# A gated FFN moved into the attention's slots, and transposes moved from DMA to TensorE and VectorE

## What was changed

`bit_ffn`, `keys_and_values` and `queries_and_value_steps` turn their operands with TensorE transposes and ScalarE copies from PSUM instead of DMA transposes. In the attention VectorE transposes each unit's exp bytes as 32-bit words in blocks of 32x32, and a store to DRAM and a load from it move the blocks. `gated_ffn` is gone: its products run in f32 within `attention_and_ffn`, for groups of four row tiles, at most one up product per half slot from slot 86 on, and its weights stream from DRAM through four SBUF slots. There is one slot per unit, 256, and 86 more, written out without loops. The bias of the projection is added a stage earlier, half of X rests in DRAM, and the sigmoid is taken as a tanh.

```diff
@@ bit_ffn, TensorE and ScalarE (keys: 16 bf16 transposes a tile; queries: 4)
-                    sp.dma_start_transpose(HT[:, i], HQ[:, i]).then_inc(ht_in[i], 16)
+                    for c in range(HC):
+                        ins = nc.tensor.transpose(pHT[:, c, :], HQ[:, i, c * P:(c + 1) * P], ident[:])
+                    ins.then_inc(h_turned, 1)
...
+                    nc.scalar.copy(HT[:, i], pHT[:]).then_inc(ht, 1)
@@ bit_ffn, GpSimd: the second FFN's weights, by ScalarE before
+            for k in range(SLICES):
+                whole = raw[:, k, :]
+                nc.gpsimd.tensor_scalar(whole, whole, winv[:, k:k + 1], ROUND, ALU.mult, ALU.add).then_inc(wshifted, 1)
...
+                nc.gpsimd.tensor_scalar(whole, whole, -ROUND, -1.0, ALU.add, ALU.max).then_inc(wfloored, 1)
...
+                nc.gpsimd.tensor_scalar(whole, whole, 1.0, None, ALU.min).then_inc(signed, 1)
@@ attention_and_ffn
+GROUP = 4
+WINDOW = GROUP * HEADS
+UP_AT = WINDOW + 22
+DOWN_AT = 2 * WINDOW + 2
+PAIR = 9
+SLOTS = DOWN_AT + 2 * PAIR + (NT // GROUP - 1) * WINDOW + 2
+        XT = g.X[:, KEPT:KEPT + DC, :]
+        WR = g.X[:, KEPT + DC:KEPT + DC + 4, :].rearrange("p s n -> p (s n)")
+        def up_due(s):
+            grp, r = divmod(s - UP_AT, WINDOW)
+            return (grp, r // 4, r % 4) if 0 <= grp < NT // GROUP and r < 4 * HC1 else None
@@ SyncE: the hop over DRAM
-                    sp.dma_start_transpose(EP[:, h % RING], E[:, h % RING].bitcast(U16)).then_inc(ep_in[h % RING], 16)
+                    sp.dma_start(EP[:, r, :].rearrange("p (a f) -> p a f", a=4),
+                                 e_scratch[r].rearrange("(a i) (b f) -> (i b) a f", a=4, b=4)).then_inc(ep_in[r], 16)
...
+                    sp.dma_start(e_scratch[r], EW[:, late % 2, :]).then_inc(ew_out[r], 16)
@@ TensorE: up and down products, and the order within a slot
+                ins = nc.tensor.matmul(pG[:, which, :], WR[:, lo:lo + P], XT[:, c, :], start=(c == 0), stop=(c == DC - 1))
...
+                ins = nc.tensor.matmul(pG[:, i, :], HT[:, j, row:row + P], WR[:, lo:lo + D], start=(j == 0), stop=(j == HC1 - 1))
...
+            for s in range(SLOTS):
                 for half in range(2):
+                    if s < UNITS:
+                        scores(s, half)
+                    due = up_due(s)
+                    if due:
+                        up(*due, half)
+                    for grp, pair, j, i in down_due(s, half):
+                        down(grp, pair, j, i)
+                    late = s - LAG
+                    if half == 0 and 0 <= late - 1 < UNITS and (late - 1) % HEADS == 0:
+                        weigh(late - 1, 0, NT)
+                    if 0 <= late < UNITS and late % HEADS:
+                        weigh(late, half * NT // 2, (half + 1) * NT // 2)
...
@@ VectorE
+            def turn(u):
+                dve.wait_ge(exped, u + 1)
+                if u >= 2:
+                    before = u - 2
+                    dve.wait_ge(ew_out[before % RING], (before // RING + 1) * 16)
+                nc.vector.transpose(EW[:, u % 2, :], E[:, u % 2, :].bitcast(U32)).then_inc(turned, 1)
...
+                    if s < UNITS:
+                        evict(s, half)
+                    if half == 0:
+                        if 0 <= s - TURN_LAG < UNITS:
+                            turn(s - TURN_LAG)
...
```

More of the change, by code:

```diff
@@ L40 @@
 GRP = 4
+KEPT = NT // 2
 def live(n):
@@ L537, in _ @@
[L537 to L554, removed]
-                    sp.dma_start_transpose(HT[:, i], HQ[:, i]).then_inc(ht_in[i], 16)
-            over_tiles(sp, body)
-            for i in range(2):
-                sp.wait_ge(tern_out[i], SLICES // 2 * 16 + 1)
+                sp.dma_start(raw[:, k, :], source).then_inc(raw_in[k], 16)
@@ new lines, in _ @@
+            for k in range(SLICES):
+                sp.wait_ge(signed, k + 1)
+                if k >= 2 * DC:
+                    lo = (k - 2 * DC) * HID1
+                    sp.dma_start(down_scratch[:, lo:lo + HID1], raw[:, k, :]).then_inc(tern_out, 16)
+                else:
+                    sp.dma_start(up_scratch[:, :, k * P:(k + 1) * P].rearrange("m p n -> p m n"),
+                                 raw[:, k, :].rearrange("p (m n) -> p m n", n=P)).then_inc(tern_out, 16)
+            sp.wait_ge(tern_out, SLICES * 16)
@@ L589, in _ @@
             ln_scalar(act)
[L590 to L603, removed]
+            nc.scalar.copy(ident[:], g.ident[:]).then_inc(ident_made, 1)
             def body(n, j):
@@ L704, in body @@
                     m = n - 4
+                    rows = row_tile(g.X, m)
+                    dve.wait_ge(o_summed, m + 1)
+                    nc.vector.scalar_tensor_tensor(out=rows, in0=pO[:], scalar=small[:, j, 1, 3:4], in1=rows,
+                                                   op0=ALU.mult, op1=ALU.add).then_inc(x_done, 1)
                     dve.wait_ge(x_done, m + 1)
@@ L804, in body @@
                     ins.then_inc(kv_summed, 1)
+                if live(n - 2):
+                    m = n - 2
+                    pe.wait_ge(kp2, m + 1)
+                    if later(m, 2):
+                        pe.wait_ge(kt, m - 1)
+                    if isinstance(m, int) and m == 0:
+                        pe.wait_ge(ident_made, 1)
+                    for h in range(HEADS):
+                        ins = nc.tensor.transpose(pKT[:, i, h, :], KP[:, i, h].rearrange("p k d -> p (k d)"), ident[:])
+                    ins.then_inc(k_turned, 1)
             over_tiles(pe, body)
@@ L965, in body @@
                     ins.then_inc(x_turned, 1)
+                if live(n - 3):
+                    m = n - 3
+                    pe.wait_ge(qround, m + 1)
+                    if later(m, 1):
+                        pe.wait_ge(qt, m)
+                    if isinstance(m, int) and m == 0:
+                        pe.wait_ge(ident_made, 1)
+                    for c in range(DC):
+                        ins = nc.tensor.transpose(pQT[:, c, :], QP[:, 1 - i, c * P:(c + 1) * P], ident[:])
+                    ins.then_inc(q_turned, 1)
                 if isinstance(n, int) and n == 1:
@@ L1004, in _, with hold @@
         def _(pool):
-            for i in range(2):
-                pool.wait_ge(v.kt_in[i], NT // 2 * 16)
             pool.wait_ge(vinv_ready, 1)
+            pool.wait_ge(bp_scaled, 1)
+            def hold(semaphore, value):
+                pool.wait_ge(semaphore, value)
+                pool.sem_inc(held_x, 1)
             def body(n, j):
                 if live(n - 4):
-                    value = row_tile(v.V, n - 4)
+                    m = n - 4
+                    value, xt = row_tile(v.V, m), row_tile(g.X, m)
                     nc.gpsimd.tensor_tensor(value, value, VINV[:], ALU.mult).then_inc(vscaled, 1)
+                    hold(xn, m + 1)
+                    nc.gpsimd.tensor_tensor(xt, xt, v.bp[:], ALU.add).then_inc(x_biased, 1)
             over_tiles(pool, body)
@@ L1074 @@
 HALF = KEYS // 2
-LAG = 7
+RING = 3
+LAG = 6
 UNPACK_LAG = 3
-def attention(nc, g, Wp, bp, q_scratch, w_scratch):
+UNITS = NT * HEADS
+GROUP = 4
+WINDOW = GROUP * HEADS
+HC1 = HID1 // P
+WORDS = KEYS // 4
+TURN_LAG = 2
+NORM_AT = HEADS + LAG
+TURN_AT = NORM_AT + 2
+PROJECT_AT = TURN_AT + 1
+GAIN_AT = PROJECT_AT + 2
+STATS_AT = GAIN_AT + 3
+NORMALIZE_AT = (33, WINDOW + 4 - 16, WINDOW + 7 - 32, WINDOW + 18 - 48)
+X_TURN_AT = (WINDOW + 3, WINDOW + 6 - 16, WINDOW + 13 - 32, WINDOW + 20 - 48)
+UP_AT = WINDOW + 22
@@ new lines, in attention_and_ffn, with head_of, tile_due, group_tile_due @@
+        gated, upped, tanhed, hidden, drawn, final = (
+            t.sem(k) for k in ("gated", "upped", "tanhed", "hidden", "drawn", "final"))
+        block = t.block()
+        def head_of(u):
+            return u % 4 * 4 + u % HEADS // 4
+        def tile_due(s, at):
+            return at_slot(s, at, HEADS, NT)
+        def group_tile_due(s, at):
+            for k in range(GROUP):
+                grp = at_slot(s, at[k] + k * HEADS, WINDOW, NT // GROUP)
+                if grp is not None:
+                    return grp * GROUP + k
+            return None
@@ new lines, in up_due, with down_due @@
+        def up_due(s):
+            grp, r = divmod(s - UP_AT, WINDOW)
+            return (grp, r // 4, r % 4) if 0 <= grp < NT // GROUP and r < 4 * HC1 else None
+        def down_due(s, half):
+            grp, r = divmod(s - DOWN_AT, WINDOW)
+            pair, r = divmod(r, PAIR)
+            if not 0 <= grp < NT // GROUP or pair > 1 or r == PAIR - 1:
+                return []
+            step, count = 2 * r + half, 2 * HC1
+            return [(grp, pair, i // 2, i % 2) for i in range(step * count // 16, (step + 1) * count // 16)]
@@ new lines, in up_position, with down_position, loads_on, used @@
+        def up_position(grp, j):
+            return 4 * HC1 * grp + 2 * j
+        def down_position(grp, pair, j):
+            return 4 * HC1 * grp + 2 * HC1 + pair * HC1 + j
+        def loads_on(position):
```

(220 more changed lines are left out.)

724 lines of the change are left out of this document (275 added, 449 removed).

## What the kernel has to compute

```
x = x + tanh(g_xattn[0]) * wkv(time_decay, time_first, layernorm(x), ctx)       # recurrence over 256 steps
x = x + tanh(g_ffn[0])   * bitlinear(gelu(bitlinear(layernorm(x), w1)), w2)     # 512 -> 2048 -> 512, rows rounded to 8 bits,
                                                                                #   weights to -1, 0, 1
x = x + tanh(g_xattn[1]) * attention(layernorm(x), ctx)                         # 16 heads of 32; 2048 queries x 2048 keys
    # q, k rounded to 8 bits per row and head, v per column; softmax;
    # weights rounded to 0..255 per row; out = weights @ v, then @ Wp + bp
x = x + tanh(g_ffn[1])   * ((sigmoid(n @ Q(w1).T) * (n @ Q(w2).T)) @ Q(w3).T)   # n = layernorm(x); 512 -> 1408 -> 512
    # Q rounds weights to -1, 0, 1
```

## Where the time went without the edit

| | us |
|---|---|
| median of 3 runs | 1498.22 (1493.87 to 1502.41) |
| profiled execution, its own time | 1495.96 |
| its span in the trace | 1493.9 |
| busy: PE / VectorE / ScalarE / GpSimd | 1056.9 / 1174.2 / 929.9 / 705.6 |
| first score product of the attention starts | 572.68 |
| mean granted TensorE clock | 0.903 |

### Its profile

The page is one execution under the profiler, slowest core; times in us unless marked ns, Lnnn a source line. Parts: engine busy times, 40 slices in busy tenths (PEclk is TensorE's granted clock), DMA queues, the critical chain, the costliest instruction groups (busy, mean ns, idle before and its releaser), DMA issues. The chain is left out here.

```text
span 1493.9 us, 25305 instructions
## 1 busy us (share of the span) xinstructions
PE 1056.9 (71%) x7427; PEld 539.3 (36%) x7536; DVE 1174.2 (79%) x1984; ACT 929.9 (62%) x1042; POOL 705.6 (47%) x647
## 2 busy tenths in 40 slices
PE   1212268987996875677777777777777766999997
PEld 0111123333443331344444444444444433444443
DVE  6999768964665976999999999999999995333332
ACT  3777256882222565888888888888888872433332
POOL 2444010001333404888888988888888890000000
PEclk9975579998998996999999999999999997999999
DMA  8200273545553695665555555555555562343342
GB/s 337 71 28 14 66 190 94 136 136 160 113 116 64 156 252 151 116 118 115 113 119 119 111 117 114 111 116 116 118 114 113 115 125 112 80 101 80 86 100 74
DMA packets 474692, 175.07 MB, mean 117 GB/s; under 512 B 444448, under 2 KB 464928, under 8 KB 473504
## 3 DMA queue, kind: packets, MB, share of 16 engines
q1 hardware_dynamic: 461984, 153.28, 46.1%
q10 hardware_dynamic: 10944, 12.72, 2.6%
q0 software_dynamic: 1728, 8.65, 2.0%
HBM read 47.59 MB, written 16.91 MB: 43 GB/s over the span
## 5 line engine op out<-in xcount | busy, mean ns | idle before, releaser
L1252 DVE TENSOR_SCALAR_CACHE_REDUCE at_SS<-at_pS,at_NQS 128x1024 f32<-128x1024 f32 x512 | 622.5, 1280 | 5.0 <-PE at_pS L1178 0.7
L1339 ACT ACTIVATE at_E<-at_SS,at_nbias 128x2048 uint8<-128x2048 f32 x256 | 512.4, 2006 | 91.9 <-POOL at_nbias L1296 88.0
L1305 POOL CAST at_ET<-at_EP 128x2048 f16<-128x2048 uint8 x256 | 483.6, 1889 | 17.4 <-PE at_pO L1190 0.8
L1178 PE MATMUL at_pS<-KT,at_QT 128*128 128x512 bf16 x915 | 317.9, 423 | 182.5 <-DVE at_SS L1252 153.9
L1190 PEld LDWEIGHTS at_pO<-VI,at_ET 128*128 128x128 f16 x4096 | 183.9, 99 | 147.5 <-issue 38.8
L1190 PE MATMUL at_pO<-VI,at_ET 128*128 128x32 f16 x4096 | 184.9, 179 | 7.1 <-POOL at_ET L1305 7.1
L1443 PE MATMUL f_pG<-KT,f_XT 128*128 128x512 f16 (+1 forms) x768 | 156.8, 365 | 11.5 <-DMA f_XT<-f_XP 10.0
L1178 PEld LDWEIGHTS at_pS<-KT,at_QT 128*128 128x128 bf16 x1024 | 66.7, 100 | 250.8 <-DVE at_SS L1252 199.3
L1296 POOL TENSOR_SCALAR at_nbias<-at_low 128x1 f32<-128x1 f32 x256 | 73.3, 286 | 137.9 <-DVE at_SS L1252 127.8
L802 PE MATMUL kv_pKV<-kv_wkv,kv_CT 128*128 128x512 f32 x256 | 113.7, 603 | 12.9 <-DMA kv_CT<-in_ctx_cols 12.7
L1515 DVE TENSOR_TENSOR f_HF<-f_SG,f_pG 128x1408 f32<-128x1408 f32 x16 | 25.9, 1621 | 107.4 <-ACT f_SG L1478 107.4
(11 more groups left out here) (200 smaller groups left out, 1394.1 us busy)
## 6 DMA issues: line engine op xcount, KB each, us to landing
f_raw<-in_w POOLq DMA_DIRECT2D x12, 704.0 KB, 4.7
wkv_rawW<-in_w SPq DMA_DIRECT2D x2, 4096.0 KB, 18.8
q_scratch<-qr_QT SPq DMA_DIRECT2D x16, 512.0 KB, 3.1
at_QT<-q_scratch ACTq DMA_DIRECT2D x64, 128.0 KB, 2.7
w_scratch<-f_tern ACTq DMA_DIRECT2D x12, 352.0 KB, 2.3
KT<-w_scratch SPq DMA_DIRECT2D x1, 4224.0 KB, 12.7
X<-in_x SPq DMA_DIRECT2D x4, 1024.0 KB, 7.9
wkv_C<-in_ctx_cols SPq DMA_DIRECT2D x8, 512.0 KB, 3.9
```

The lines of the kernel that those rows point to most:

```text
L1178: ins = nc.tensor.matmul(pS[:, half, 512 * w:512 * w + 512], QT[:, h, :], g.KT[:, h, lo:lo + 512], start=True, stop=True)
L1252: nc.vector.tensor_scalar(SS[:, h % RING, half * HALF:(half + 1) * HALF], pS[:, half, :], NQS[:, bass.ds(q, 1), h:h + 1].rearrange("p a h ...
L1305: nc.gpsimd.tensor_copy(ET[:, r], EP[:, r].bitcast(U8).rearrange("p c (q b) -> p c b q", b=2)).then_inc(unpacked, 1)
L1339: nc.scalar.activation(E[:, h % RING].rearrange("p (c q b) -> p c b q", b=2, q=P), SS[:, h % RING, :].rearrange("p (c b q) -> p c b q", b= ...
```

## Forecast, written ahead of the run

VectorE was taken to set the pace where the change acts, with TensorE above it in FFN slots: 565 us before scores, 284 without FFN, 660 with FFN and 175 after sum to 1684; predicted 1685 us, range 1590 to 1780.

## Measured

The kernel now needs 30.3% more time.

The changed kernel takes 1947.4 us in the median of four runs (1944.86 to 1960.05), the kernel before, timed beside it, 1496.05: a ratio of 1.3026, 95% interval 1.2954 to 1.3099. Slower was forecast; the 1947.4 us lie above the range.

The account below looks back on a forecast made before the run.

Parts of the forecast that it names:

- Scores start near 565 us: Stages before the attention: quantized FFN, queries and keys taken together as 7 us gained, so scores start near 565 us.
- 86 slots at 3.3 us, 284 us: Attention slots without FFN: two VectorE evictions plus a word transpose of 0.6 us, 3.3 us each, 284 us.
- slots 86 to 255 in 660 us: Attention slots with f32 FFN products: up slots 3.8 us, down slots 4.4, free slots 3.3, together 660 us.
- 176 products after the last score, 175 us: End after the last score: remaining FFN products, 157 us, plus some 18 us of chain.
- The way to the other side: Attention: transpose hides in gaps, f32 products fit TensorE's idle time, slots stay 2.67 us, total 1423 us; faster given 0.06.

## Review

### Why the prediction was right on the direction and wrong on the size

The forecast was 1685 us, slower, by a sum of the engines' work. The direction was right; the time came out at 1947.4 us, 30% above 1496 us.

**The main cause of the outcome** is what the exp weights now go through in the attention, in two parts of like size. First, SyncE's queue. It works in order and carries the hop over DRAM (a store and a load of 256 KB per unit, a unit being one head of one row tile) and the FFN's weights. Each load waited for its own store to land, 3.1 to 3.3 us, before the next store could go out, and loads of weights asked for 5 or 6 slots ahead stood up to 12.1 us, in the run with only the load moved, for a place in SBUF with the next hops behind them. Issuing the load a slot later, and the unpack and the weighing with it, took the kernel from 1947 to 1850 us (the unpack alone a slot later: 1916 us); asking for the weights 4 and 2 slots ahead on top of that, to 1742 us. These 206 us are almost half of the 450 that were lost, and no arithmetic was touched. Second, VectorE, which was already full (198.27 of 200 us busy before), got a transpose of 0.71 us per unit: with the load moved, a unit without FFN takes 3.23 us at 94% VectorE, against 2.54 us before (572.7 to 1222.8 us for 256 units). Over 256 units that is some 177 us, worked out from the two paces; no run takes the transpose alone out. The difference of 0.69 us a unit is close to the transpose's 0.71, and ScalarE's exp with its read, 2.59 and 0.18 us, stays below the 3.23.

The scores before, after, and with both of SyncE's waits gone (duration ns min/median/max, first and last start):

```profile
L1178 PE MATMUL at_pS<-KT,at_QT x915: 376/379/634, 572.7 to 1222.8; 128*128 128x512 bf16 x183
L1323 PE MATMUL at_pS<-KT,at_QT x916: 376/379/634, 658.1 to 1752.4; 128*128 128x512 bf16 x184
L1324 PE MATMUL at_pS<-KT,at_QT x1024: 376/379/634, 659.0 to 1558.0; 128*128 128x512 bf16 x171
```

Where the 452 us between the two spans lie: 85 before the first score, 444 from the first to the last score (650 before, 1094 after), less 77 after it (271 before, 194 after). Without SyncE's two waits the 444 are 249: the 177 of VectorE's pace and 71 more, 170 slots at 3.65 instead of 3.23 us, in which TensorE with f32 products is 93% busy. With three quarters of the columns left out of every FFN product but the first of its sum, these slots fell to 3.42 us: TensorE's products hold them up for some 40 of the 71 us.

Of the 262 us between the forecast and the measured time, 93 lie before the first score, 39 and 111 in the slots without and with FFN, and 19 after the last score. With both of SyncE's waits gone the kernel took 1741.8 us, 57 above the forecast and inside its range of 1590 to 1780: the sum of the engines' work comes near a kernel without these waits, though 94 us too little before the first score and 39 too much in the slots with FFN partly cancel.

**"Scores start near 565 us"** was the first wrong step; they start at 658. The prediction took the earlier stages as 7 us gained and priced neither GpSimd's new work nor, in the quantized FFN and the queries, the transposes and copies that replace the transfers. The rounding of weights moved to GpSimd, where one instruction on 1408 columns takes up to 5.8 us, and VectorE's SBUF instructions of 0.43 to 0.54 us took up to 5.2 us beside it. With ScalarE rounding again, scores started at 611.5 us and none of these normalizations took over 0.55 us: 46 of the 85 us. The other 39 were read only from the traces: with that undone the quantized FFN still hands over 19 us later than before (first key product at 365.8 against 346.7 us), the keys and the queries with their stores take some 10 us more each. What of it the new transposes and copies cost was not tried.

The Trainium skill, page "SBUF — State Buffer", section "SBUF: two separate sides", calls the port pair that VectorE and GpSimd share "an exclusive lock, not a bandwidth split", held for the whole instruction by whichever starts first, a GpSimd instruction or a VectorE one that works in a two-port mode or reads two SBUF inputs. The trace fits: VectorE's 0.54 us instruction started at 329.60 us, 0.9 us into one of GpSimd's, and ended 0.3 us behind it, after 5.16 us, while the reduction behind it kept its 0.69 us inside GpSimd's next one. No row tells which mode either of the two ran in.

**"86 slots at 3.3 us, 284 us"** and **"slots 86 to 255 in 660 us"** were near the engines' limits and wrong as times. They were 323 and 771 us; with SyncE's waits gone they were 278 and 621 us. The failed step is that the sum took the slowest engine of each slot and left out the transfer that ties them: the prediction says of the old DMA transposes that they do not end last, and puts the hop in their place at nothing. What stood on SyncE's queue, the hop and the loads of weights, cost 206 us. The old transfer had one issue per unit; the new one has two, and the second waits for the first one's landing on the queue that must issue the next.

The Trainium skill, page "DMA: Bandwidth & Descriptors", section "Anatomy of one DMA — SWDGE (gpsimd) path", says of transfers issued by GpSimd that their fixed cost is mostly completion latency, and that this can be long above all when HBM is written. These were issued by SyncE, and no run tells completion from transfer: the medians from issue to landing were 3.3 us for the store and 3.1 for the load. A write to DRAM was not the longer one throughout: with both of SyncE's waits gone the store took 2.1 us, the load 3.1.

That 3.3 us a slot came so close to the 3.23 is in part luck, for two errors cancel. The prediction read 75 units in 200 us of the kernel before, 2.67 us each; the row of that window, 600 to 800 us, counts 158 evictions, two a unit: 79 units of 2.53 us. The transpose, put at 0.6 us, took 0.71.

```profile
L1252 DVE TENSOR_SCALAR_CACHE_REDUCE at_SS<-at_pS,at_NQS x158: 1274/1280/1285, 598.9 to 799.1; 128x1024 f32<-128x1024 f32 x158
```

The same count puts TensorE's earlier work at 1.8 us a unit and not 1.9, which by itself takes some 15 us off the 660 forecast for the slots with FFN.

**"176 products after the last score, 175 us"** came to 194 us, and 183 with SyncE's waits gone. The size of an f32 product, forecast at 0.89 us, held there: 181 FFN products kept TensorE busy for 165.7 of the 194 us, 0.92 us each.

**The way to the other side**, 1423 us, in which the transpose would hide in VectorE's gaps at 2.67 us a unit (2.54 as measured), did not come: even with SyncE's waits gone a slot without FFN took 3.23 us, and VectorE was then busy 94%.

### What to carry to other kernels

An in-order issuing queue is an engine: give it a line in the sum, with every wait that it stands at and what stands behind that wait. Where a transfer goes out and comes back, put the second half a step later than the next first half, and ask for other loads only when their place will be free; here 206 us hung on three lags. When no engine is full in a window, follow the chain of waits before trusting a sum of busy times.

### What the runs showed that was not expected

- Asking for weights earlier made the kernel slower: with the load from DRAM a slot later it took 1850 us with the weights asked for 6 and 5 slots ahead, and 1742 us with 4 and 2.
- ScalarE's exp to bytes went from 2006 to 2588 ns for the same 128x2048 elements; both read their input in order, but the output's step went from 2 to 4 bytes and its runs from 128 to 512 elements. Which of the two it is was not tried.
- GpSimd's rounding instructions on 128x1408 f32 took 1.54, 5.31 and 4.08 us in the mean, for multiply-add, add-max and a single minimum; the last two never fell below 5.0 and 3.8 us, though the third does less arithmetic than the first. Whether they are slow by themselves was not tried.
- The granted clock was 0.59 in the 323 us without FFN, between the levels of 1.2 and 2.4 GHz, and 0.93 with FFN, at TensorE busy 64% and 79%. The pace did not follow it: with the load a slot later the clock was 0.61 and the slot 3.22 us.
